# A vision tower on one core: pixels laid out in contiguous columns by GpSimd ahead of the patch convolution, with a new merge of the two streams

## Chip, cores and metric

One Trainium2 chip, one of its cores. The metric is the device time of one execution in microseconds (us), lower is better.

## What is computed

64 images of 3 x 224 x 224 go through a small vision tower. The part that the change touches is the first step, the patch convolution: 14 x 14 patches of 3 x 16 x 16 pixels, each multiplied by a 768 x 128 matrix.

```python
patches = x.reshape(B, 3, GRID, P, GRID, P)
patches = patches.transpose(0, 2, 4, 1, 3, 5).reshape(B, NPATCH, 3 * P * P)
tok = patches @ conv_w + conv_b
h = jnp.concatenate([cls, tok], axis=1) + pos_embed
for i in range(DEPTH):                      # 4 layers
    y = layernorm(h, ln1_w[i], ln1_b[i])
    # 8 heads of 16, softmax attention, projection
    h = h + (o @ proj_w[i] + proj_b[i])
    y = layernorm(h, ln2_w[i], ln2_b[i])
    y = jax.nn.gelu(y @ fc1_w[i] + fc1_b[i], approximate=False)
    h = h + (y @ fc2_w[i] + fc2_b[i])
```

Behind the tower (its final layer norm, a second class token) come a retention block, a mixture of 8 experts with two of them chosen per token, a linear attention with decay, and a second mixture of 8 experts. All of it is float32.

## The kernel before

**Tiling.** Features stand on the partitions, tokens on the free axis. Two images make a group of 2 x 198 = 396 columns. Two groups are in flight at a time, stream A and stream B, each with tiles and semaphores of its own (keysA, keysB and so on; psA and psB are four banks of PSUM each). A loop of 4 iterations holds 4 rounds each, and each round takes one group through the whole network in either stream: 4 x 4 x 2 groups of 2 images.

**Order of the work.** `stream()` writes down the operations of one stream with what each follows. `merged()` plans both streams: it goes through time with the durations of `TIMES` (latency, step and a weight called favour for each kind of operation), takes the operation that can start first, and among those of an engine that could start nearly as early the one with the highest priority. `AHEAD` lowers the priority of stream A, `LOAD_COUNTS` says how much a table load of ScalarE counts. The result, `ORDER`, is the fixed order in which TensorE, ScalarE and VectorE run; each engine issues strictly in order, with waits on semaphores in front. GpSimd and SyncE aren't planned: they go through `ORDER` and act where certain operations stand in it.

**Pixels.** `load_images` (L531) is issued by SyncE: 12 DMAs for a group, each 16 partitions (pixel rows of a patch) of one image, one channel and one of two halves of the patch's columns. 96 partitions hold 14 rows of 216 pixels; partitions 48 to 95 have the same rows, shifted by 8 pixels. They land in the arena, which lies over the high and low parts of the attention's keys (G.keys); the linear attention uses it too. In the loop SyncE loads a stream's next images once that stream's second linear residual is added, at the place of the gate of the second mixture (op "gate", n = 1).

**The convolution** (L763) is eight matmuls per image, each with a weight tile of 96 x 128 and 196 columns. The profile records a float32 matmul as two records. The columns of one matmul are the pixels j, j + 16, j + 32 and so on of a row, 64 bytes apart:

```python
for j in range(HALF):
    mm = pe.matmul(G.ps[:, i, 0:GRID * GRID], cw[:, j, :],
                   G.x[0:CK, i, :, j:j + PATCH * (GRID - 1) + 1:PATCH],
                   start=(j == 0), stop=(j == HALF - 1))
```

**What follows it.** VectorE adds the position embedding (conv_h, L1146), and LN and the attention's projections follow. At the place of a stream's second convolution (`("pe", "conv", NB - 1)`) GpSimd waits for it and then clears the keys: two memsets of 3168 columns (L1331, L1332) and four of 788 (L1337). ScalarE's first k_read of layer 0 (L1033) waits for the first of the six, VectorE's first k_low (L1173) for all of them. L1280 is a VectorE operation of the mixtures (term), L952 and L975 are their up and down matmuls, L944 is the gate and L965 turns the finished gates round for TensorE (gateT), L869 is the MLP's second matmul, L772 the LN's mean.

Of the kernel before, what the change touches and what calls it, by code (L numbers as in the profile page):

```python
# [20 lines left out]
BATCH, CH, IMG, PATCH, D = 64, 3, 224, 16, 128  # L21
# [4 lines left out]
NB = 2  # L26
# [61 lines left out]
class Group:  # L88
# [10 lines left out]
    "attn": {"av": (0.88, 0.81, 2345.2), "exp": (0.494, 0.381, -2500.4), "headsum": (0.501, 0.3, -4343.4),  # L99
        "o_read": (0.336, 0.215, -427.7), "o_scale": (0.351, 0.268, -1451.7), "proj": (0.5, 0.338,  # L100
        -2991.8), "proj_add": (0.417, 0.333, -1611), "rsum": (0.672, 0.593, 1635.5), "st": (0.539,
        0.422, -5941)},
    "conv": {"conv": (5.494, 5.315, -1166.8), "conv_h": (0.362, 0.302, -5659.9)},
    "linear": {"av": (0.88, 0.81, 1360.6), "decay": (1.037, 0.954, -6731.5), "floor": (0.57, 0.487, -4961),
        "k_scale": (0.565, 0.505, -3234.1), "norm": (0.831, 0.668, 3384.8), "o_read": (0.481, 0.381,
        -1364.1), "proj": (0.829, 0.665, -2906.4), "proj_add": (0.56, 0.483, -2958.5), "q_scale":
        (0.559, 0.499, -4672.5), "qk": (0.932, 0.769, -5216.9), "qk_square": (0.501, 0.401, -623.8),
        "rnorm": (1.181, 1.096, -4532.6), "st": (0.915, 0.771, -55.6), "v": (1.037, 0.873, -4365.6),
        "v_read": (0.597, 0.497, 53.8)},
    "ln_full": {"center": (0.847, 0.665, 1860), "center_read": (0.891, 0.761, -1491.9), "rstd": (1.081, 0.994,  # L110
        2923.1), "scale": (0.567, 0.484, -52.7), "stat": (0.829, 0.665, 4605)},
    "ln_h": {"rstd": (0.745, 0.658, 1391.3), "scale": (0.36, 0.268, 1109), "square": (0.36, 0.258, 1102.7),
        "stat": (0.5, 0.3, 579.9)},
    "ln_z": {"rstd": (1.082, 1.112, -1493.7), "scale": (0.567, 0.484, -2841.7), "square": (0.524, 0.423,
        2992), "stat": (0.829, 0.665, -4207.6)},
    "mlp": {"fc1": (0.498, 0.274, 1001.2), "fc2": (0.498, 0.335, 867.9), "fc2_add": (0.423, 0.363, -3700.4),
        "gelu": (0.743, 0.633, 3404.1)},
    "moe": {"acc": (0.57, 0.487, 5566.6), "ct_read": (0.495, 0.405, -2664.5), "down": (0.828, 0.665,
        -5471.5), "gap_exp": (0.206, 0.113, -620.5), "gate": (0.865, 0.721, -2275.2), "gateT": (0.35,
        0.179, -978.7), "gates": (2.551, 2.465, 2716.4), "hid_relu": (0.591, 0.475, -4467.4),  # L120
        "hid_tanh": (0.591, 0.473, -5670.9), "spread": (0.331, 0.167, 466.9), "spread_read": (0.501,
        0.381, 1032.8), "term": (0.629, 0.541, 2281.5), "top": (1.343, 1.272, -3038), "up": (0.828,
        0.665, -1637)},
    "moe0_out": {"affine": (0.704, 0.608, 1235.5), "out_add": (0.571, 0.511, 738.5), "rstd": (1.081, 0.994,
        268.3), "scale": (0.557, 0.497, -2236.8), "square": (0.532, 0.439, -1.4), "stat": (0.828, 0.665,
        2423), "sum_z": (0.57, 0.51, -4018.1)},
    "moe1_out": {"out_add": (0.563, 0.503, -1411.3), "out_read": (0.597, 0.497, -3479.1), "out_turn": (0.6,
        0.436, 2268)},
    "qkv": {"k_low": (0.62, 0.648, -2735.2), "k_read": (0.58, 0.605, -5005.3), "max": (0.969, 0.886,
        -2934.7), "max_parts": (0.564, 0.392, -3895.3), "max_rows": (0.519, 0.355, -2197.4), "q_read":  # L130
        (0.591, 0.473, -2186.6), "q_shift": (0.619, 0.537, -2153), "q_split": (1.025, 0.944, 2061.3),
        "qk": (0.828, 0.665, -5345.5), "smax": (0.584, 0.432, 2887.8), "v": (1.036, 0.792, 2984.2),
        "v_read": (0.597, 0.622, 2659.4)},
    "retention": {"av": (1.509, 1.347, -1774.1), "exp": (0.742, 0.642, -2130), "max": (0.56, 0.486, 1565.3),
        "max_parts": (0.388, 0.328, 21.2), "o_scale": (1.168, 1.093, 69.6), "probsum": (1.506, 1.344,
        3814.7), "q_read": (0.501, 0.381, -1378.3), "q_round": (0.367, 0.307, 934.5), "qk": (0.829,
        0.665, -5550.8), "rsum": (1.017, 0.914, 4153.1), "smax": (0.511, 0.35, -1657.1), "st": (1.461,
        1.298, -234), "v": (1.037, 0.873, -1525.4), "v_read": (0.597, 0.494, 5958.9)},
    "tower_out": {"tower_out": (0.689, 0.629, 2258.8)},
# [245 lines left out]
AHEAD = -57.2  # L385
LOAD_COUNTS = 0.021
# [40 lines left out]
def tower_kernel(nc, x, conv_w, pos_t, vecs, w_qk, w_v, w_v_pad, w_p, w_fc1, w_fc2, w_ret, w_lin, coef, gates, gate_b,  # L427
# [4 lines left out]
    with ExitStack() as ctx:  # L432
        def sb(name, shape, dt=F32):
            return ctx.enter_context(nc.sbuf_tensor(name, shape, dt))
# [43 lines left out]
        for g in range(NG):  # L478
# [10 lines left out]
            assert NB * GRID * XW <= 2 * KW  # L489
# [4 lines left out]
            G.q_parts = sb(f"q_parts{t}", [D, 4, NC], F32R)  # L494
            G.q = sb(f"q{t}", [D, 2, NC])
# [22 lines left out]
            G.x_in = sem(f"x_in_{t}")  # L518
            G.s = {n: sem(f"{n}_{t}") for n in NAMES}
            G.out_done = sem(f"out_done_{t}")  # L520
            assert G.out_done.num - G.x_in.num == len(NAMES) + 1
# [12 lines left out]

# [181 lines left out]

        with nc.Block() as block:
            @block.gpsimd
            def _(pool):
                for G in groups:  # L720
                    pool.sem_clear(G.x_in)

# [23 lines left out]
        with nc.Fori(0, ITERS) as it:  # L746
            with nc.Block() as block:

                @block.tensor
                def _(pe):  # L750
                    for g, (engine, op, i, _, _, kind, n, rnd, counts) in ORDER:
# [571 lines left out]
                def _(pool):  # L1323

                    for g, (engine, op, i, _, _, kind, _, rnd, counts) in ORDER:
                        if (engine, op, i) != ("pe", "conv", NB - 1):
                            continue
                        G, done = groups[g], counts.get("zeroed", 0)
                        pool.wait_ge(G.s["conv_psum"], counts.get("conv_psum", 0) + NB)
                        high, low = (G.keys[:, k * KW:(k + 1) * KW].bitcast(F32) for k in range(2))  # L1330
                        pool.memset(high, 0.0).then_inc(G.s["zeroed"], 1)  # L1331
# [93 lines left out]
```

## Time and profile before

| | |
|---|---|
| time, median of 3 runs | 7886.99 us (7881.01 to 7897.8) |
| the profiled execution | 7885.45 us |
| its span, first to last instruction | 7883.5 us |
| mean granted TensorE clock | 0.974 |
| DMA packets' time on queue q1 (loads) | 9.2% of 16 engines' span |

The span is divided into a prologue of 138 us (weights, constants, the first images) and four iterations. Within an iteration a round takes 478 us once the streams have settled; stream B is then ahead of A by 43 to 47 us. The page of the profile gives busy shares of engines, the groups of instructions and the chain that ended last; the timeline view gives single instructions, with the idle time of the engine before them and what ended it.

### The profile page before, as it was taken

To read this page: it belongs to the slowest core of one execution; us is meant where nothing else is said; L and a number is where in the kernel's file an instruction comes from. 1 tells how busy PE (TensorE), PEld (TensorE's weight loads), DVE (VectorE), ACT (ScalarE), POOL (GpSimd) and SP (SyncE) were. 2 spreads that over 40 slices of the span, in tenths; PEclk is the share of its full clock that TensorE was granted. 3 is DMA by queue.
4 is the path that set the end of the run, shared out by engine and by line. 5 is a ranking of instruction groups with operands and counts; after the bars stand their busy time and mean duration, and the time that the engine had idled before them with its cause. 6 is when DMAs were issued, how large, how long until landed. Compare 5 with 4: busy or idle time off the path is not lost. (4 is left out here: it accounts for less than half of the span.)

```text
span 7883.5 us, 118656 instructions
## 1 busy us (share of the span) xinstructions
PE 6932.9 (88%) x42852; PEld 4807.7 (61%) x42852; DVE 3943.7 (50%) x8532; ACT 5426.7 (69%) x11316; POOL 281.2 (4%) x204
## 2 busy tenths in 40 slices
PE   4899898989889899898888989989898898988989
PEld 3656656566565666656556565665656656566665
DVE  3636456364463635546355463644635546364553
ACT  1776767677576776767757577685775757677676
POOL 1000000000000000000000000000000000000000
PEclk9999999999999999999989999999998999999999
DMA  3011020200202002020010201102010020100202
GB/s 86 1 13 15 1 27 1 25 2 1 27 1 25 2 1 27 1 25 2 9 19 1 26 1 13 15 1 26 1 19 9 1 26 1 18 10 1 27 1 26
DMA packets 115836, 105.38 MB, mean 13 GB/s; under 512 B 8020, under 2 KB 113760, under 8 KB 114624
## 3 DMA queue, kind: packets, MB, share of 16 engines
q1 hardware_dynamic: 102240, 91.19, 9.2%
q10 hardware_dynamic: 13024, 6.49, 0.4%
q8 instruction: 367, 6.01, 0.3%
q14 instruction: 205, 1.68, 0.1%
HBM read 91.17 MB, written 6.49 MB: 12 GB/s over the span
## 5 line engine op out<-in xcount | busy, mean ns | idle before, releaser
L1103 ACT ACTIVATE workA<-psA,vec 128x396 f32<-128x396 f32 x768 | 448.0, 590 | 319.6 <-PE psA L952 310.5
L975 PE MATMUL psB<-workB,w 128*128 128x396 f32 x1536 | 642.5, 501 | 0.0
L975 PE MATMUL psA<-workA,w 128*128 128x396 f32 x1536 | 642.0, 504 | 0.0
L1103 ACT ACTIVATE workB<-psB,vec 128x396 f32<-128x396 f32 x768 | 443.7, 590 | 287.4 <-PE psB L952 282.6
L1050 ACT ACTIVATE workB<-psB 99x396 f32<-99x396 f32 x1024 | 485.9, 497 | 180.5 <-PE psB L830 170.6
L1050 ACT ACTIVATE workA<-psA 99x396 f32<-99x396 f32 x1024 | 482.8, 498 | 149.8 <-PE psA L830 137.8
L828 PE MATMUL psA<-q_partsA,keysA 128*99 128x198 f32 x2048 | 487.4, 282 | 109.7 <-ACT workA L1050 62.7
L828 PE MATMUL psB<-q_partsB,keysB 128*99 128x198 f32 x2048 | 498.7, 289 | 79.3 <-ACT workB L1050 65.9
L1181 DVE TENSOR_REDUCE negmA<-psA 99x4 f32<-99x788 f32 x512 | 480.1, 973 | 12.5 <-PE psA L804 9.7
L1181 DVE TENSOR_REDUCE negmB<-psB 99x4 f32<-99x788 f32 x512 | 477.7, 973 | 10.3 <-PE psB L804 5.4
L952 PE MATMUL psA<-workA,w 128*128 128x396 f32 x1024 | 436.7, 511 | 33.6 <-ACT workA L1103 32.3
L952 PE MATMUL psB<-workB,w 128*128 128x396 f32 x1024 | 430.1, 504 | 27.4 <-ACT workB L1103 15.9
L828 PEld LDWEIGHTS psA<-q_partsA,keysA 128*99 128x99 f32 x2048 | 337.3, 165 | 164.7 <-issue 105.1
L830 PE MATMUL psA<-q_partsA,keysA 128*99 128x198 f32 x2048 | 433.5, 256 | 0.0
L830 PE MATMUL psB<-q_partsB,keysB 128*99 128x198 f32 x2048 | 433.0, 257 | 0.0
L1280 DVE SCALAR_TENSOR_TENSOR workB<-psB,vec,qB 128x396 f32<-128x396 f32 x224 | 140.7, 628 | 575.1 <-PE psB L975 573.8
L828 PEld LDWEIGHTS psB<-q_partsB,keysB 128*99 128x99 f32 x2048 | 341.0, 167 | 122.1 <-issue 103.3
L975 PEld LDWEIGHTS psA<-workA,w 128*128 128x128 f32 x1536 | 289.3, 192 | 203.4 <-issue 22.3
L975 PEld LDWEIGHTS psB<-workB,w 128*128 128x128 f32 x1536 | 284.6, 190 | 201.6 <-issue 16.6
L1173 DVE SCALAR_TENSOR_TENSOR keysA<-psA,vec,keysA 16x394 fp32r<-16x394 f32 x512 | 319.2, 623 | 157.9 <-ACT keysA L1033 130.0
L804 PE MATMUL psA<-keysA,q_partsA 128*99 128x198 f32 x2048 | 316.2, 278 | 81.4 <-DVE negmA L1181 41.4
L1173 DVE SCALAR_TENSOR_TENSOR keysB<-psB,vec,keysB 16x394 fp32r<-16x394 f32 x512 | 319.1, 623 | 136.1 <-ACT keysB L1033 126.1
(374 smaller groups left out, 15345.1 us busy)
## 6 DMA issues: line engine op xcount, KB each, us to landing
arenaA<-in_x SPq DMA_DIRECT2D x204, 189.0 KB, 9.8
arenaB<-in_x SPq DMA_DIRECT2D x204, 189.0 KB, 9.6
w<-in_m_w SPq DMA_DIRECT2D x2, 2048.0 KB
out<-workB ACTq DMA_DIRECT2D x16, 198.0 KB
out<-workA ACTq DMA_DIRECT2D x16, 198.0 KB
w<-in_m_w SPq DMA_DIRECT2D x2, 1024.0 KB
wqk<-in_w_qk SPq DMA_DIRECT2D x1, 1024.0 KB
fc<-in_w_fc SPq DMA_DIRECT2D x2, 512.0 KB
```

The costliest lines, as they stand in the source:

```text
L804: mm = pe.matmul(G.ps[0:TT, (i * NB + b) % 4, qt * TOK:(qt + 1) * TOK], G.q_parts[:, i // 4, b * TOK + qt * TT:b * TOK + (qt + 1) * TT], G ...
L828: pe.matmul(o, G.k_high[:, 4 * grp + j, keys_of], G.q_parts[:, grp, b * TOK:(b + 1) * TOK], start=True, stop=False)
L830: mm = pe.matmul(o, G.k_low[:, 4 * grp + j, keys_of], G.q_parts[:, 2 + grp, b * TOK:(b + 1) * TOK], start=False, stop=True)
L952: pe.matmul(bank(G, r % 2), w1[n][:, i, :], src[:, :], start=True, stop=True)\
L975: pe.matmul(bank(G, 2 + e % 2), w2[n][:, i, :], G.hid[:, i % 4, :], start=(f == 0), stop=(f == ft - 1)).then_inc(S["down"], 1)
L1050: act.activation(G.ring[0:TT, i % RING, :], G.ps[0:TT, i % 2, 0:2 * TOK], ACT.Exp, scale=HD ** -0.5).then_inc(S["exp"], 1)
L1103: act.activation(G.hid[:, i % 4, :], bank(G, r % 2), ACT.Gelu_apprx_tanh if n == 0 else ACT.Relu, bias=v("m0_b1" if n == 0 else "m1_b1", i ...
L1173: dve.scalar_tensor_tensor(out=real(G.k_low[r, i, :]), in0=real(bank(G, 2 + i // 4)[r]), scalar=v("qk_b", 4 * n + 2 + i // 4)[r], in1=real ...
L1181: dve.tensor_reduce(G.negm[:, i], src, X, ALU.max, negate=True).then_inc(S["max"], 1)
L1280: dve.scalar_tensor_tensor(out=G.acc if i == 0 else G.sq, in0=bank(G, 2 + i % 2), scalar=v("m0_b2" if n == 0 else "m1_b2", i), in1=G.cb[:, ...
```

## The change

1. The arena's rows of pixels are 224 wide in place of 216 (the DMAs still write 216).
2. `spread_columns` is new. For each of the two images of a group GpSimd copies, for each of eight column positions j, the 196 pixels of the patches side by side: 96 partitions x 8 x 196. Image 0 goes to a new view of the tile q_parts, image 1 to the start of the arena, where image 0's pixels have been read. Each copy is awaited before the next.
3. It runs for both groups in a new block part before the loop, and in the loop at the place of each gate with n = 1, behind the wait for that stream's pixels.
4. The convolution reads these blocks. Its first wait, for the pixels, becomes a wait of each image for its copy.
5. `TIMES`, `AHEAD` and `LOAD_COUNTS` are new: the convolution's latency and step go from (5.494, 5.315) to (2.83, 2.66), all other durations stay, and all favours change. So `ORDER` changes for all engines.

```diff
-    "conv": {"conv": (5.494, 5.315, -1166.8), "conv_h": (0.362, 0.302, -5659.9)},
+    "conv": {"conv": (2.83, 2.66, -2611), "conv_h": (0.362, 0.302, -9811.4)},
...
-AHEAD = -57.2
-LOAD_COUNTS = 0.021
+AHEAD = -70
+LOAD_COUNTS = 0.093
...
-            G.x = G.arena[:, 0:NB * GRID * XW].rearrange("p (b y w) -> p b y w", b=NB, y=GRID)
+            G.x = G.arena[:, 0:NB * GRID * IMG].rearrange("p (b y w) -> p b y w", b=NB, y=GRID)
...
+            place = -(-nc.sbuf_base // 32) * 32
             G.q_parts = sb(f"q_parts{t}", [D, 4, NC], F32R)
+            spare = nc.alloc_sbuf_tensor_at(f"spare{t}", [D, 4 * NC], F32, offset=place)
+            G.x_cols = [home[0:CK, 0:HALF * GRID * GRID].rearrange("p (j s) -> p j s", j=HALF) for home in
+                        (spare, G.arena)]
...
-                        eng.dma_start(G.x[p:p + PATCH, b], src[:, :, half * HALF:half * HALF + XW]).then_inc(G.x_in, 16)
+                        eng.dma_start(G.x[p:p + PATCH, b, :, 0:XW], src[:, :, half * HALF:half * HALF + XW]).then_inc(G.x_in, 16)
...
+        def spread_columns(pool, G, loaded, done):
+
+            pool.wait_ge(G.x_in, loaded)
+            for b in range(NB):
+                src = G.x[0:CK, b].rearrange("p y (x r) -> p (y x) r", r=PATCH)[:, :, 0:HALF]
+                pool.tensor_copy(G.x_cols[b], src.rearrange("p s j -> p j s")).then_inc(G.columns, 1)
+                pool.wait_ge(G.columns, done + b + 1)
...
+            @block.gpsimd
+            def _(pool):
+                for G in groups:
+                    spread_columns(pool, G, XWAIT, 0)
...
                         if op == "conv":
+                            if rnd > 0:
+                                pe.wait_ge(G.columns, NB * (rnd - 1) + i + 1)
                             if rnd > 0 and i == 0:
-                                pe.wait_ge(G.x_in, XWAIT * rnd)
                                 pe.wait_ge(S["out_sb"], at["out_sb"])
                             for j in range(HALF):
                                 mm = pe.matmul(G.ps[:, i, 0:GRID * GRID], cw[:, j, :],
-                                               G.x[0:CK, i, :, j:j + PATCH * (GRID - 1) + 1:PATCH],
+                                               G.x_cols[i][:, j, :],
                                                start=(j == 0), stop=(j == HALF - 1))
...
-                    for g, (engine, op, i, _, _, kind, _, rnd, counts) in ORDER:
-                        if (engine, op, i) != ("pe", "conv", NB - 1):
-                            continue
+                    for g, (engine, op, i, _, _, kind, n, rnd, counts) in ORDER:
                         G, done = groups[g], counts.get("zeroed", 0)
+                        if (op, i) == ("conv", NB - 1):
...
+                        elif op == "gate" and n == 1:
+
+                            spread_columns(pool, G, XWAIT * (rnd + 1), NB * rnd)
```

## Rows read from the trace of the kernel before

**Rows 1.** The page: span, and busy time of each engine (part 1).

```profile
span 7883.5 us, 118656 instructions
PE 6932.9 (88%) x42852; PEld 4807.7 (61%) x42852; DVE 3943.7 (50%) x8532; ACT 5426.7 (69%) x11316; POOL 281.2 (4%) x204
```

**Rows 2.** Instructions of two lines: record durations, min/median/max in ns (L763 convolution, L869 MLP).

```profile
L763 PE MATMUL psA<-arenaA,cw x512: 493/510/581, 149.8 to 7432.7; 96*128 96x196 f32 x171
L869 PEld LDWEIGHTS psB<-workB,fc x512: 185/190/193, 218.2 to 7643.8; 128*128 128x128 f32 x171
L869 PE MATMUL psB<-workB,fc x512: 328/331/436, 218.4 to 7644.0; 128*128 128x198 f32 x171
```

**Rows 3.** Timeline about A's convolution; start us, duration us, engine, line, operation, [idle before].

```profile
1131.52 10.91 PE L763 MATMUL psA<-arenaA,cw 96*128 96x196 f32 x32
...
1137.13 0.36 DVE L1146 TENSOR_TENSOR hA<-psA,posb 128x196 f32<-128x196 f32 x1 [6.90 <-PE psA L763]
...
1142.25 0.83 PE L772 MATMUL psA<-workA,meanm 128*128 128x198 f32 x2
```

**Rows 4.** Timeline, TensorE, the eight records of an MLP product.

```profile
1167.19 1.52 PE L869 MATMUL psB<-workB,fc 128*128 128x198 f32 x8
```

**Rows 5.** Stretches behind convolutions; A:B us, then columns of this view's header, with PEclk.

```profile
core 0: us, PE busy (x) PEld busy (x) DVE busy (x) ACT busy (x) POOL busy (x), PEclk, DMA share, GB/s
...
1096.00:1099.00 3.00, 3.00 (x9) 2.02 (x9) 0.64 (x2) 1.54 (x5) 2.99 (x2) 0.56 0.02 6
...
1142.00:1143.00 1.00, 1.00 (x5) 0.94 (x4) 0.36 (x1) 0.14 (x1) 0.45 (x1) 0.50 0.00 0
```

**Rows 6.** Timeline, TensorE and VectorE, A's gate (L944) and B's convolution.

```profile
1081.71 0.86 PE L944 MATMUL psA<-wg,zA 128*99 128x8 f32 x8 [1.20 <-DVE zA L1154]
...
1084.56 5.55 PE L763 MATMUL psB<-arenaB,cw 96*128 96x196 f32 x16
...
1087.41 0.19 DVE L1273 TENSOR_TENSOR ccA<-lgA,ccA 99x32 bf16<-99x32 f32 x1
...
1090.24 5.64 PE L763 MATMUL psB<-arenaB,cw 96*128 96x196 f32 x16
...
1095.70 0.84 PE L772 MATMUL psB<-workB,meanm 128*128 128x198 f32 x2
```

**Rows 7.** Busy time in one steady round, columns as in rows 5.

```profile
1096.00:1574.00 478.00, 429.64 (x2670) 297.18 (x2670) 243.63 (x531) 340.70 (x708) 17.48 (x13) 0.98 0.09 11
```

**Rows 8.** Timeline, GpSimd: the clearing of B's keys, first and last of three.

```profile
1096.01 2.74 POOL L1331 MEMSET keysB<- 128x3168 f32 x1 [422.44 <-PE psB L763]
...
1101.49 3.41 POOL L1337 MEMSET keysB<- 32x788 f32 x4
```

**Rows 9.** Waits of SyncE ahead of the loop: total us, times, longest us.

```profile
SPq L705 <- DMA arenaB<-in_x: 15.2, 1, 15.2
```

**Rows 10.** Timeline, SyncE: loads of pixels as issued.

```profile
1033.63 6.23 SPq L531 DMA_DIRECT2D arenaB<-in_x  x12
...
1076.49 6.63 SPq L531 DMA_DIRECT2D arenaA<-in_x  x12
...
2028.24 6.92 SPq L531 DMA_DIRECT2D arenaA<-in_x  x12
```

**Rows 11.** A stretch at the end of A's load, columns as in rows 5.

```profile
1094.00:1096.00 2.00, 2.00 (x7) 1.85 (x7) 0.08 (x1) 0.00 (x0) 0.00 (x0) 0.50 0.78 145
```

**Rows 12.** Timeline, ScalarE: A's output leaves at the end of the first iteration.

```profile
2066.41 0.30 ACTq L1125 DMA_DIRECT2D out<-workA  x1
```

**Rows 13.** Groups by line: the largest of the table loads of ScalarE.

```profile
L999 ACT ACT_TABLE_LOAD x296 | 379.8, 1283 | 5.2
```

**Rows 14.** Timeline, VectorE: B's first k_low (L1173), and the term behind it.

```profile
1104.93 2.59 DVE L1173 SCALAR_TENSOR_TENSOR keysB<-psB,vec,keysB 16x394 fp32r<-16x394 f32 x4
...
1107.56 0.63 DVE L1280 SCALAR_TENSOR_TENSOR workA<-psA,vec,qA 128x396 f32<-128x396 f32 x1
```

**Rows 15.** Line 1337's instructions: who waited for them, us and times.

```profile
  DVE keysA L1173: 20.1, 12
```

More of the change, by code:

```diff
@@ L110 @@
[L110 to L138, printed above, removed]
@@ new lines @@
+    "ln_full": {"center": (0.847, 0.665, 4010.4), "center_read": (0.891, 0.761, 698.2), "rstd": (1.081, 0.994,
+        6009.6), "scale": (0.567, 0.484, -2224.4), "stat": (0.829, 0.665, 10802)},
+    "ln_h": {"rstd": (0.745, 0.658, 251.3), "scale": (0.36, 0.268, 1557.2), "square": (0.36, 0.258, 992),
+        "stat": (0.5, 0.3, 1577.9)},
+    "ln_z": {"rstd": (1.082, 1.112, -789.7), "scale": (0.567, 0.484, -3252.3), "square": (0.524, 0.423,
+        4141.8), "stat": (0.829, 0.665, -3023)},
+    "mlp": {"fc1": (0.498, 0.274, 430.6), "fc2": (0.498, 0.335, 312.2), "fc2_add": (0.423, 0.363, -3747.9),
+        "gelu": (0.743, 0.633, 5033.7)},
@@ new lines @@
+    "moe": {"acc": (0.57, 0.487, 8402.2), "ct_read": (0.495, 0.405, -5198.6), "down": (0.828, 0.665,
+        -5580.1), "gap_exp": (0.206, 0.113, -1985.6), "gate": (0.865, 0.721, -705.7), "gateT": (0.35,
+        0.179, -2331.3), "gates": (2.551, 2.465, 5800.7), "hid_relu": (0.591, 0.475, -5926.9),
+        "hid_tanh": (0.591, 0.473, -6506), "spread": (0.331, 0.167, 3037.6), "spread_read": (0.501,
+        0.381, 1648.3), "term": (0.629, 0.541, 3803.8), "top": (1.343, 1.272, -730.2), "up": (0.828,
+        0.665, -2008.1)},
@@ new lines @@
+    "moe0_out": {"affine": (0.704, 0.608, 2698.3), "out_add": (0.571, 0.511, -2016.8), "rstd": (1.081, 0.994,
+        -1922.8), "scale": (0.557, 0.497, -3971.1), "square": (0.532, 0.439, 132), "stat": (0.828,
+        0.665, -917.4), "sum_z": (0.57, 0.51, -6156)},
+    "moe1_out": {"out_add": (0.563, 0.503, -1505.8), "out_read": (0.597, 0.497, -3751.8), "out_turn": (0.6,
+        0.436, 3846)},
+    "qkv": {"k_low": (0.62, 0.648, -5784.5), "k_read": (0.58, 0.605, -8098.7), "max": (0.969, 0.886,
+        -5584.5), "max_parts": (0.564, 0.392, -5438.5), "max_rows": (0.519, 0.355, -4218.2), "q_read":
+        (0.591, 0.473, -5186.7), "q_shift": (0.619, 0.537, -4283.3), "q_split": (1.025, 0.944, 4090.2),
+        "qk": (0.828, 0.665, -4982), "smax": (0.584, 0.432, 3280.2), "v": (1.036, 0.792, 5117.4),
+        "v_read": (0.597, 0.622, 5045.2)},
@@ L140 @@
+    "tower_out": {"tower_out": (0.689, 0.629, 4473.6)},
 }
@@ L518, in tower_kernel @@
             G.x_in = sem(f"x_in_{t}")
+            G.columns = sem(f"columns_{t}")
             G.s = {n: sem(f"{n}_{t}") for n in NAMES}
             G.out_done = sem(f"out_done_{t}")
-            assert G.out_done.num - G.x_in.num == len(NAMES) + 1
+            assert G.out_done.num - G.x_in.num == len(NAMES) + 2
         s_load, s_fold, s_ps, s_const = sem("load"), sem("fold"), sem("fold_psum"), sem("const")
@@ L721, in _ @@
                     pool.sem_clear(G.x_in)
+                    pool.sem_clear(G.columns)
         def wait(eng, sem_, count):
@@ L1323, in _ @@
                 def _(pool):
-                    for g, (engine, op, i, _, _, kind, _, rnd, counts) in ORDER:
-                        if (engine, op, i) != ("pe", "conv", NB - 1):
-                            continue
+                    for g, (engine, op, i, _, _, kind, n, rnd, counts) in ORDER:
                         G, done = groups[g], counts.get("zeroed", 0)
-                        pool.wait_ge(G.s["conv_psum"], counts.get("conv_psum", 0) + NB)
-                        high, low = (G.keys[:, k * KW:(k + 1) * KW].bitcast(F32) for k in range(2))
-                        pool.memset(high, 0.0).then_inc(G.s["zeroed"], 1)
-                        pool.memset(low, 0.0).then_inc(G.s["zeroed"], 1)
-                        low = low.rearrange("p (t j b n) -> p t j b n", t=2, j=4, b=NB)
-                        for j in range(4):
-                            pool.wait_ge(G.s["zeroed"], done + 2 + j)
-                            pool.memset(low[32 * j:32 * j + 32, :, j, :, 1:TOK], 1.0).then_inc(G.s["zeroed"], 1)
-                        pool.wait_ge(G.s["zeroed"], done + 6)
+                        if (op, i) == ("conv", NB - 1):
+                            pool.wait_ge(G.s["conv_psum"], counts.get("conv_psum", 0) + NB)
+                            high, low = (G.keys[:, k * KW:(k + 1) * KW].bitcast(F32) for k in range(2))
+                            pool.memset(high, 0.0).then_inc(G.s["zeroed"], 1)
+                            pool.memset(low, 0.0).then_inc(G.s["zeroed"], 1)
+                            low = low.rearrange("p (t j b n) -> p t j b n", t=2, j=4, b=NB)
+                            for j in range(4):
+                                pool.wait_ge(G.s["zeroed"], done + 2 + j)
+                                pool.memset(low[32 * j:32 * j + 32, :, j, :, 1:TOK], 1.0).then_inc(G.s["zeroed"], 1)
+                            pool.wait_ge(G.s["zeroed"], done + 6)
+                        elif op == "gate" and n == 1:
+                            spread_columns(pool, G, XWAIT * (rnd + 1), NB * rnd)
                 @block.sync
```

29 lines of the change are left out of this document (17 added, 12 removed).

## The prediction

> **What bounds the kernel now.** I read the page first: TensorE is busy for 88% of the span, ScalarE for 69%, VectorE for 50%, GpSimd for 4% [rows 1]. Two streams of images (A and B) are merged so that one fills TensorE while the other waits, so what counts is time on TensorE's queue. The instructions of single lines come next: the patch convolution is 512 records a stream, of 510 ns for 196 columns, while the MLP's second product, which also changes weights at every matmul, runs 198 columns in 331 ns [rows 2]. Records overlap at their ends, so I take the rate from starts in the timeline. The convolution of one group of two images starts at 1131.52 and the next matmul at 1142.25: 10.73 us for 32 records, 335 ns each [rows 3]. Eight MLP records last 1.52 us [rows 4]; less the last one's own 0.33 us, over seven starts, that is 170 ns, or 168 for 196 columns. The one takes its columns 16 elements apart, the other side by side: half the rate, at the same count of columns.
>
> Next I looked at the granted clock around it. It falls to 0.50 (1.2 GHz) in the second half of each convolution and is still there behind it: in stream B from 1096 to 1099 the mean is 0.56 though the strided matmuls ended at 1095.7, in A the clock is still 0.50 from 1142 to 1143 [rows 3, 5]. The convolution itself hardly notices (5.55 us for the image at mostly full clock, 5.64 at half) [rows 6]: its bound is the read of the pixels.
>
> **What the change removes.** At 168 ns, 32 records take 5.4 us where 10.7 to 11.0 stood. There are 4 iterations of 4 rounds of 2 streams, so 32 such pairs: 32 x 5.35 = **171 us** off TensorE's queue. The weight loads beside it don't bound this: the MLP's own take 190 ns (PEld) and overlap, with a record every 168 ns [rows 2, 4].
>
> If the faster convolution keeps the clock up (over a whole steady round, most of it matmuls read side by side, the mean is 0.98 [rows 7]), the tails go too: 2.9 us at half clock behind B's, worth 1.4, and 0.75 us behind A's, worth 0.4; 1.8 us in each of the 12 rounds that have this pattern, **22 us**. Lower bound 0, upper bound twice that, as the starts of the iterations have a longer stretch of half clock.
>
> **What it exposes.** VectorE now stands still while a convolution runs (its wait of 6.90 us at 1137.13) [rows 3]; a shorter wait there is gain. But A's gate chain on VectorE, which ends at 1087.6 (1087.41 + 0.19), lies behind B's first image [rows 6]. With 2.7 us of cover that image would end at 1087.3, so this chain is just covered, and what follows it has less to hide behind. TensorE is idle for 48 of the 478 us of a steady round [rows 7], a tenth, although the other stream fills in; of time set free I let twice that share go idle, a fifth of the 171, **34 us**; bounds 0 and 80 (half of it, if the streams are bound by their own chains there).
>
> **What it adds on GpSimd.** Two copies per group, each 96 partitions x 1568 elements, read 16 elements apart. The trace has no copy on GpSimd. From below: the memset of 3168 elements takes 2.74 us, 0.87 ns each [rows 8], so 1.4 us. From above: three times that, 4.1 us, as a copy reads and writes and the strided read may halve its rate as it does TensorE's. I take **2.8 us**, twice the memset's rate, since the one strided row halves. A pair is then 5.6 us.
> The Trainium skill, "GPSIMD Engine Reference", section "Performance pitfalls for Q7 kernels", says that a read with steps over 8 bytes costs about 2.9 cycles per element in place of 1.9; with the 1.2 GHz of that page an estimate is 3.8 us a copy. By it the sum of the covered case would change by 2 us only, that of the first rival by about 25 us. No row shows it.
>
> Where do they lie? Before the loop, B's pair comes after B's pixels have landed: **+6 us**, once (A's pair lies beside B's load, on which SyncE waits 15.2 us after issuing it [rows 9]). In the loop B's pixels are asked for at 1033.63 and its convolution starts at 1084.56, A's at 1076.49 and 1131.52 [rows 3, 6, 10]. A load occupies the DMA engines for some 19 us: A's is still at work for part of 1094 to 1096, with a share of 0.78 [rows 11]. So columns are ready at 1033.6 + 19 + 5.6 = 1058 and 1076.5 + 19 + 5.6 = 1101, 26 and 30 us early. TensorE's new wait costs nothing, and nothing queues behind it. The copies at an iteration's end start at the latest 2028.24 + 19 and are done by 2053, before the last output leaves at 2066 [rows 10, 12]. SyncE's queue is untouched: the loads have the same rows of 864 bytes.
>
> **Sum of the covered case**, against the profiled run's 7885.5 us (span 7883.5; median of the runs 7887.0): 7885.5 - 171 - 22 + 34 + 6 = 7732, taken as **7730**. The merge made anew shifts every engine's order, for which no row has a price. What it could win or lose is in the rows: the largest of the groups of table loads is 296 of 1.28 us, 380 us of ScalarE [rows 13], and TensorE's 48 idle us a round. A merge that changes 3 us of these 48 in each of 16 rounds moves the time by 48 us either way; zero is taken. Own range of this case 7665 to 7790.
>
> **Rival 1: GpSimd's queue turns round on the keys.** GpSimd goes through the merged order: at a stream's gate of the second MoE it now waits for that stream's pixels and copies, at the second convolution it clears that stream's keys. In the trace A's gate (1081.71) is ahead of B's convolution (1084.56, 1090.24) [rows 6]. If that holds, B's clearing is queued behind A's copies: A's pixels land at 1095.5, the pair ends at 1101.2, and the six memsets need 8.9 us more (1096.01 to 1104.90 now [rows 8]), so 1110.1. VectorE's first k_low of B waits for the last of them: it starts at 1104.93 today, 0.03 us behind the memset [rows 8, 14], and with faster convolutions it would be due at about 1099. So it comes 5.2 us later than now where it should come 5.8 us earlier, and VectorE is strictly in order, so A's terms of the MoE stand behind it (1107.56) [rows 14], and through them A's down matmuls; ScalarE's k_read waits for the first memset, until 1104. A's matmuls already fed cover perhaps 4.5 of these 11 us, some six up or down products of 0.67 us (a 396-column product is four times 168 ns). Price 12 rounds x 6.5 = 78: **7810**, own range 7770 to 7870. For it: today's order, and that A's k_low already waits for this memset (20.1 us in 12 times) [rows 15], so GpSimd is not slack there. Against it: the gate precedes by 2.9 us only, and all phases move in a new merge; a gate 6 us later goes behind B's second convolution, one 10 us earlier has its pixels in time. Then there is no such stall.
>
> **Rival 2, slower: slow strided copies in that same place.** With t for one copy, the rounds of rival 1 lose (2t - 5.6) + 6.5 us against the covered case, less what A's work covers. The covered case is 155 us ahead of today; 12 x (6.5 + 2t - 5.6) + 2t = 160 gives t = 5.9 us, 3.8 ns per element, over four times the memset's rate. At 8 us a copy it gives 7810 + 12 x 10.4 + 10 = **7945**. Against it: no row has GpSimd so slow; covered copies of even 12 us would do no harm.
>
> **Rival 3: it doesn't do what it says.** If 335 ns were the price of 96 rows with new weights each time and not of the stride, TensorE gains nothing, only the prologue is added: **7892**. Against it: the MLP pays the same weight loads at 168 ns. The same result comes from a merge that is worse by all that is gained.
>
> **How the numbers follow.** Covered case 0.48; rival 1 0.33; rival 2 0.08; rival 3 0.05; a merge that is better still, below 7665, 0.06. The likeliest gives 7730. The range takes the covered case and most of rival 1 and leaves about 2 in 10 outside: 7665 to 7850. A measurement can tell about 0.2% (16 us) from no change. Slower by more than that: rival 2 and a little of rival 3, 0.09. Within it: most of rival 3 and the end of rival 1, 0.06. Faster 0.85.
>
> **What would show it.** Records of the convolution at 166 to 168 ns start to start, a pair in 5.4 us; records of about 330 ns in place of 510; granted clock over 0.98, from 0.974. GpSimd's copies: their duration, and whether a pair stands ahead of B's memsets. If it does, VectorE waits before k_low of B on GpSimd, for some 10 us, 12 times. The prediction is wrong below if the clock or the merge gives more than a round's 3 us, wrong above if those waits stand there or if the wait on the columns appears on TensorE.

## The result, and the profile after

The changed kernel takes 7899.87 us in the median (7891.49 to 7910.08), the kernel before 7882.61 us beside it: ratio **1.0019**, 95% interval 1.0011 to 1.0027. So nothing was gained, where some 155 us had been forecast: the kernel is 0.2% slower, by more than the interval, and the time lies outside the range that was given.

The page of the changed kernel, span and busy times:

```profile
span 7898.1 us, 118768 instructions
...
PE 6792.7 (86%) x42852; PEld 4712.7 (60%) x42852; DVE 4002.2 (51%) x8532; ACT 5444.0 (69%) x11324; POOL 478.8 (6%) x272
```

TensorE has 140 us less work than in [rows 1], and the span is 14.6 us longer. GpSimd's work rose by 198 us. The convolution, by its line (L784 now; record durations in ns), did what was asked:

```profile
L784 PE MATMUL psB<-spareB,cw x256: 329/329/696, 146.9 to 7388.3; 96*128 96x196 f32 x128
```

329 ns where [rows 2] have 510. The timeline of TensorE in the same round as [rows 6], from A's gate (L965) through B's two images to the next matmul:

```profile
1085.68 0.86 PE L965 MATMUL psA<-wg,zA 128*99 128x8 f32 x8 [1.20 <-DVE zA L1175]
...
1088.53 2.89 PE L784 MATMUL psB<-spareB,cw 96*128 96x196 f32 x16
...
1091.81 2.88 PE L784 MATMUL psB<-arenaB,cw 96*128 96x196 f32 x16
...
1094.71 0.50 PE L793 MATMUL psB<-workB,meanm 128*128 128x198 f32 x2
```

Sixteen records last 2.89 us: less the last one's own 0.33, over fifteen starts, 171 ns each. B's two images and what stands between them take 6.2 us where [rows 6] have 11.1. The clock stays at full, too. But A's gate is still ahead of B's convolution by 2.9 us, to the digit as before, and so GpSimd's queue, by its timeline, is this:

```profile
1102.61 2.84 POOL L546 COPY spareA<-arenaA 96x1568 f32<-96x1568 f32 x1 [39.35 <-DMA arenaA<-in_x]
1105.51 2.80 POOL L546 COPY arenaA<-arenaA 96x1568 f32<-96x1568 f32 x1
1108.37 2.74 POOL L1352 MEMSET keysB<- 128x3168 f32 x1
1111.05 2.75 POOL L1353 MEMSET keysB<- 128x3168 f32 x1
1113.86 3.17 POOL L1358 MEMSET keysB<- 32x788 f32 x4
```

A's two copies stand ahead of the clearing of B's keys. B's second image had left TensorE at 1094.7; its keys are cleared from 1108.37 to 1117.03. SyncE had issued A's load at 1080.45:

```profile
1080.45 6.35 SPq L537 DMA_DIRECT2D arenaA<-in_x  x12
```

so the pixels were there 22.2 us after that. Behind the clearing stand ScalarE (k_read, L1054), VectorE (k_low, L1194), and TensorE's first product of B's heads (L825):

```profile
1111.15 2.40 ACT L1054 ACTIVATE keysB<-psB,vec 32x394 fp32r<-32x394 f32 x4 [10.15 <-POOL keysB L1352]
...
1114.31 0.96 PE L825 MATMUL psB<-keysB,q_partsB 128*99 128x198 f32 x4 [9.57 <-ACT vaB L1059]
...
1117.05 1.27 DVE L1194 SCALAR_TENSOR_TENSOR keysB<-psB,vec,keysB 16x394 fp32r<-16x394 f32 x2 [14.99 <-POOL keysB L1358]
```

The brackets are the idle time of each engine: 10.15, 9.57 and 14.99 us. In the view of waits (total us, times, longest us) those of VectorE and ScalarE for B's clearing stand 12 times, in the three later rounds of each of four iterations, as said in rival 1:

```profile
DVE keysB L1194 <- POOL keysB L1358: 163.3, 12, 15.3
...
ACT keysB L1054 <- POOL keysB L1352: 114.9, 12, 10.5
...
DVE keysA L1194 <- POOL keysA L1358: 20.1, 12, 1.7
```

The third row is the wait of [rows 15], unchanged. What B's wait does to TensorE and its clock is in the stretches of the same round (columns in the first line):

```profile
core 0: us, PE busy (x) PEld busy (x) DVE busy (x) ACT busy (x) POOL busy (x), PEclk, DMA share, GB/s
...
1088.00:1095.00 7.00, 6.68 (x41) 5.93 (x40) 2.82 (x16) 2.40 (x7) 0.00 (x0) 1.00 1.15 117
...
1095.00:1103.00 8.00, 8.00 (x33) 5.04 (x32) 3.44 (x8) 5.27 (x12) 0.39 (x1) 1.00 0.91 109
...
1103.00:1111.00 8.00, 1.74 (x6) 0.67 (x4) 0.00 (x0) 0.00 (x0) 7.88 (x3) 0.86 0.00 0
...
1111.00:1117.00 6.00, 2.69 (x7) 1.84 (x8) 0.00 (x0) 5.26 (x10) 5.77 (x6) 0.50 0.00 0
```

TensorE works for 1.74 of the 8 us in which both others stand, and then runs at 0.50 of its clock (1.2 GHz) from 1111 to 1117, when work is there again. A whole round takes 480.7 us, against 478 in [rows 7], at a mean of 0.99 against 0.98, and its TensorE work is 10.4 us less:

```profile
1108.40:1589.10 480.70, 419.24 (x2667) 289.98 (x2667) 246.31 (x530) 340.77 (x708) 29.09 (x17) 0.99 0.09 11
```

Over the span the mean clock is 0.980, before it was 0.974.

### The profile page after: what moved, and what is told of

The parts are those of the page before. It is cut to its first block and busy times, and to the rows that moved or that the text cites. A ratio compares the mean times of both kernels' runs of the same rounds, so it can differ in the third digit from the quotient of the medians.

```text
span 7898.1 us, 118768 instructions
## 1 busy us (share of the span) xinstructions
PE 6792.7 (86%) x42852; PEld 4712.7 (60%) x42852; DVE 4002.2 (51%) x8532; ACT 5444.0 (69%) x11324; POOL 478.8 (6%) x272
## 5 line engine op out<-in xcount | busy, mean ns | idle before, releaser
L996 PE MATMUL psA<-workA,w 128*128 128x396 f32 x1536 | 656.3, 513 | 0.6 <-DVE workA L1301 0.5
L825 PE MATMUL psB<-keysB,q_partsB 128*99 128x198 f32 x2048 | 319.6, 280 | 194.2 <-ACT vaB L1059 132.0
L1194 DVE SCALAR_TENSOR_TENSOR keysB<-psB,vec,keysB 16x394 fp32r<-16x394 f32 x512 | 319.3, 624 | 296.3 <-POOL keysB L1358 163.3
L973 PE MATMUL psA<-workA,w 128*128 128x396 f32 x1024 | 439.0, 513 | 28.3 <-ACT workA L1124 27.9
L1301 DVE SCALAR_TENSOR_TENSOR workB<-psB,vec,qB 128x396 f32<-128x396 f32 x224 | 140.7, 628 | 573.7 <-PE psB L996 571.2
L546 POOL COPY spareB<-arenaB 96x1568 f32<-96x1568 f32 x17 | 48.7, 2865 | 6202.5 <-DMA arenaB<-in_x 6202.5
```

The lines of the kernel that those rows point to most:

```text
L825: mm = pe.matmul(G.ps[0:TT, (i * NB + b) % 4, qt * TOK:(qt + 1) * TOK], G.q_parts[:, i // 4, b * TOK + qt * TT:b * TOK + (qt + 1) * TT], G ...
L973: pe.matmul(bank(G, r % 2), w1[n][:, i, :], src[:, :], start=True, stop=True)\
L996: pe.matmul(bank(G, 2 + e % 2), w2[n][:, i, :], G.hid[:, i % 4, :], start=(f == 0), stop=(f == ft - 1)).then_inc(S["down"], 1)
L1194: dve.scalar_tensor_tensor(out=real(G.k_low[r, i, :]), in0=real(bank(G, 2 + i // 4)[r]), scalar=v("qk_b", 4 * n + 2 + i // 4)[r], in1=real ...
L1301: dve.scalar_tensor_tensor(out=G.acc if i == 0 else G.sq, in0=bank(G, 2 + i % 2), scalar=v("m0_b2" if n == 0 else "m1_b2", i), in1=G.cb[:, ...
```

## The experiments

Ratios are to the kernel before, timed beside each. 0.001 is 7.9 us.

### 1. The same copies, in another place

**First theory:** the gain is there and is lost again because B's keys are cleared behind A's copies. **Rivals:** the new merge lost it; or the convolution's time had been cover for other chains, so there was no gain to lose. Four kernels cross the two merges with the place of A's copies. In the diffs `...` stands for lines left out; where an experiment makes more or fewer copies, the counts that TensorE waits for were changed to match, which the diffs don't show.

```diff
+                    later = []
                     for g, (engine, op, i, _, _, kind, n, rnd, counts) in ORDER:
...
                             pool.wait_ge(G.s["zeroed"], done + 6)
+                            while g == 1 and later:
+                                spread_columns(pool, *later.pop(0))
                         elif op == "gate" and n == 1:
-                            spread_columns(pool, G, XWAIT * (rnd + 1), NB * rnd)
+                            if g == 0:
+                                later.append((G, XWAIT * (rnd + 1), NB * rnd))
+                            else:
+                                spread_columns(pool, G, XWAIT * (rnd + 1), NB * rnd)
+                    while later:
+                        spread_columns(pool, *later.pop(0))
```

> The changed kernel with one thing moved: GpSimd does stream A's copies behind the clearing of stream B's keys, not ahead of it (the orders of TensorE, ScalarE and VectorE are the changed kernel's). Theory (the whole gain is eaten by B's keys being cleared behind A's copies): the 10.2 us wait of ScalarE and the 15 us wait of VectorE on GpSimd go, 12 times; with the 9.6 us of idle TensorE in the wait's shadow, less a little, the time falls by about 11 to 13 us in each of 12 rounds, to 7740 to 7770. Rival (the new order or a loss of cover ate the gain, the wait lies beside other work): within 20 us of 7900.

Measured: 7792.86 us, ratio **0.9870** (0.9855 to 0.9885). Only GpSimd's order differs; those of TensorE, ScalarE and VectorE are the same.

The changed kernel with the old merge:

```diff
-    "conv": {"conv": (2.83, 2.66, -2611), "conv_h": (0.362, 0.302, -9811.4)},
+    "conv": {"conv": (5.494, 5.315, -1166.8), "conv_h": (0.362, 0.302, -5659.9)},
...
-AHEAD = -70
-LOAD_COUNTS = 0.093
+AHEAD = -57.2
+LOAD_COUNTS = 0.021
```

> The changed kernel with the times, favours and weights of the kernel before, so its merged order, but with the contiguous columns and GpSimd's copies in their place. Theory of the wait: in the kernel before, A's gate is ahead of B's convolution too, so the same wait stands here 12 times, and the time is 7880 to 7920. Rival (the new merge is what lost the time): 7760 or below.

Measured: 7913.81 us, 1.0022 (1.0013 to 1.0031).

The new merge in the kernel before, so the same lines with their signs turned round and nothing else of the change:

> The kernel before, strided convolution and no copies, with the new merge alone. The planner's durations are then too short for the convolution. Theory of the wait: the orders differ little in worth, 7870 to 7920. Rival (the new merge is bad by itself): over 7990.

Measured: 7879.24 us, 0.9976 (0.9967 to 0.9986).

The old merge with A's copies behind, so the first two diffs together:

> The old merged order with contiguous columns, and A's copies moved behind B's clearing. Theory of the wait: within 25 us of the same move in the new merge, so 7740 to 7790. Rival (the merge decides): apart from it by over 60 us.

Measured: 7795.64 us, 0.9872 (0.9857 to 0.9887).

**What follows.** Moving the copies is worth 0.0149 in the new merge and 0.0150 in the old. Between the merges the difference is 0.0003 and 0.0002 with copies, well inside the intervals; in the kernel before, the new merge gains 0.0024 (19 us). The merge is out as a cause of the loss. The place of two copies costs 0.0149 x 7883 = 117 us, 9.8 us in each of 12 rounds. With them behind, ScalarE doesn't wait for GpSimd any more, and VectorE's wait in B is down from 163.3 us to A's size:

```profile
DVE keysB L1194 <- POOL keysB L1359: 20.0, 12, 1.7
```

It fell short of the 7740 to 7770 that I had put down, though: 0.9870 of 7883 us is 7780, and the covered case of the prediction was 7730. Something else took about 50 us. The kernel with the old merge, 7796 us, lies just above its range of 7740 to 7790, and 3 us from its counterpart.

### 2. What the copies still cost

The same round in the trace with the copies behind: GpSimd's second copy for A, VectorE's term (L1301, one input in PSUM), two additions of the mixture on VectorE (L1306, both inputs in SBUF), and TensorE's next product of B's heads:

```profile
1095.32 2.83 POOL L546 COPY arenaA<-arenaA 96x1568 f32<-96x1568 f32 x1
...
1094.99 0.63 DVE L1301 SCALAR_TENSOR_TENSOR workA<-psA,vec,qA 128x396 f32<-128x396 f32 x1
...
1095.65 2.94 DVE L1306 TENSOR_TENSOR q_bfA<-q_bfA,workA 128x396 f32<-128x396 f32 x1
...
1101.79 0.57 DVE L1306 TENSOR_TENSOR q_bfA<-q_bfA,workA 128x396 f32<-128x396 f32 x1
...
1101.91 0.59 PE L825 MATMUL psB<-keysB,q_partsB 128*99 128x198 f32 x4 [3.60 <-DVE keysB L1194]
```

The addition that meets the copy takes 2.94 us, the other 0.57; it ends 0.44 us after the copy does, as if it had only then been let through. Of the 448 additions of this line, 42 are over 0.45 us longer than the median, each under a copy, together by 77 us. In the kernel before there was none. **Second theory:** VectorE's instructions of this kind stand for as long as a GpSimd instruction runs. Then short copies must help. **Rival:** they have slack.

The Trainium skill, "GPSIMD Engine Reference", section "Key points", says that GpSimd shares its SBUF interfaces with VectorE, with contention for VectorE's instructions in a 2-port mode or with two SBUF inputs. The trace agrees: L1306 has two SBUF inputs and takes 2.94 us, and the L1301 beside it, which reads PSUM, takes its 0.63 us under copies as well.

With the copies behind the clearing, each in eight pieces:

```diff
-                pool.tensor_copy(G.x_cols[b], src.rearrange("p s j -> p j s")).then_inc(G.columns, 1)
-                pool.wait_ge(G.columns, done + b + 1)
+                src = src.rearrange("p s j -> p j s")
+                for j in range(HALF):
+                    pool.tensor_copy(G.x_cols[b][:, j, :], src[:, j, :]).then_inc(G.columns, 1)
+                pool.wait_ge(G.columns, done + HALF * (b + 1))
```

> A's copies behind B's clearing, and each copy of 1568 elements made as eight of 196 (one column position each). Second theory (VectorE's additions of two tiles in SBUF, L1306, that meet a GpSimd copy stand until that copy ends: 42 of them lost 77 us in the trace with the copies behind): with eight short copies one stands for 0.4 us at most, the lengthened ones go, and the time falls from about 7793 by 30 to 70 us. Rival (those additions have slack, or GpSimd keeps its turn over a row of instructions): within 15 us of 7793; overhead of the short instructions makes a pair longer than 5.7 us.

Measured: 7744.33 us, **0.9814** (0.9801 to 0.9827): 44 us off. The row of GpSimd, and the same addition and product:

```profile
1097.29 3.02 POOL L548 COPY arenaA<-arenaA 96x196 f32<-96x196 f32 x6
...
1096.77 0.89 DVE L1308 TENSOR_TENSOR q_bfA<-q_bfA,workA 128x396 f32<-128x396 f32 x1
...
1100.98 0.59 PE L827 MATMUL psB<-keysB,q_partsB 128*99 128x198 f32 x4 [1.53 <-DVE keysB L1196]
```

The addition takes 0.89 us, though an image's copies are longer, 3.92 in place of 2.83 us. No addition of this line is over 0.45 us longer than the median any more. TensorE stands 1.53 us ahead of the product in place of 3.60, and the clock of the profiled runs, whole copies first, then pieces, is higher:

```profile
core 0: 7784.8 us, clock 0.983
```

```profile
core 0: 7746.9 us, clock 0.988
```

0.005 of 7747 is 39 us of full clock that is granted again, near the whole 44 us. So the held additions seem to cost their time largely through the lower clock that comes with TensorE's longer idle stretches. How much is the hold itself and how much the clock is not shown: no run separates them.

The pieces in their old place, so the last diff in the changed kernel:

> The changed kernel with its copies in eight pieces each, in their old place ahead of B's clearing. The wait of ScalarE and VectorE for the clearing stays (it starts when the pixels have landed, plus the pair), and lengthened additions were 55 us, most of them of B and away from that wait: 7850 to 7895. Rival (the split alone removes all): below 7800.

Measured: 7921.05 us, 1.0040 (1.0025 to 1.0055), 17 us slower than whole copies there. The held additions (33 in the changed kernel's trace, for 55 us) are gone there too, and the time went up: the pair of copies ahead of the clearing takes 7.4 us, not 5.7. That is 20 us in 12 rounds, of the 33 by which VectorE's wait grew (163.3 us with whole copies):

```profile
DVE keysB L1196 <- POOL keysB L1360: 196.5, 12, 16.9
```

My bound was too low; I had not charged the pieces' overhead to the place where it is exposed. The rest of the longer wait is not explained. In their old place the pieces' 17 us loss is no more than the longer pair costs, so freeing 55 us of held additions gained nothing there: pieces help only where the copies are covered.

No copies at all. GpSimd only waits for the pixels (for A's behind the clearing), the rows are 216 wide again, and the convolution reads pixels as they landed, so the kernel leaves out the layout and its values are not the reference's:

```diff
-                                pe.wait_ge(G.columns, NB * (rnd - 1) + i + 1)
+                                pe.wait_ge(G.x_in, XWAIT * rnd)
...
-                                               G.x_cols[i][:, j, :],
+                                               G.x[0:CK, i].rearrange("p y w -> p (y w)")[:, j * GRID * GRID:(j + 1) * GRID * GRID],
```

> The changed kernel's merge and its contiguous convolution, with no GpSimd copies at all: the convolution reads 8 x 196 pixels side by side as they landed, so its values are of other pixels than the reference's. This is the change with its price taken away. If queue and held additions are all that the copies cost, it equals the split copies behind the clearing, within 15 us, 7720 to 7760. If much of the forecast gain was never there (cover lost, clock), it lies above 7770.

Measured: 7723.58 us, **0.9792** (0.9777 to 0.9807). This is the gain with the price of the copies taken away, 2.1%, 164 us; the split copies are 17 us from it by the ratios, 2 more than I had allowed, with intervals that overlap. Its clock:

```profile
core 0: 7716.0 us, clock 0.989
```

Each whole copy made twice, behind the clearing:

```diff
-                pool.tensor_copy(G.x_cols[b], src.rearrange("p s j -> p j s")).then_inc(G.columns, 1)
-                pool.wait_ge(G.columns, done + b + 1)
+                for k in range(2):
+                    pool.tensor_copy(G.x_cols[b], src.rearrange("p s j -> p j s")).then_inc(G.columns, 1)
+                    pool.wait_ge(G.columns, done + 2 * b + k + 1)
```

> A's copies behind B's clearing, each copy of 1568 elements made twice in a row. Theory of the held additions: the twofold exposure doubles what they lose, so plus 40 to 80 us over about 7793. Rival (copies behind the clearing are covered): within 15 us of 7793, since the columns are ready over 20 us early either way.

Measured: 7865.04 us, 0.9973 (0.9962 to 0.9984). That is 0.0103 or 81 us over the single copies by the ratios (72 between the medians, which stand beside different runs of the kernel before). 76 additions of L1306 (L1307 there) were held in its trace, for 145 us. So copies that nobody waits for still cost over 1 us of the kernel's time each (64 more of them in the loop), and the rival, that they are covered, is out. The clock is lower here too, 0.977.

### 3. Short clearing as well

With the copies in eight pieces behind the clearing, the two long memsets in eight pieces each:

```diff
-                            pool.memset(high, 0.0).then_inc(G.s["zeroed"], 1)
-                            pool.memset(low, 0.0).then_inc(G.s["zeroed"], 1)
+                            for part, last in ((high, 1), (low, 2)):
+                                for k in range(8):
+                                    c = KW // 8
+                                    mi = pool.memset(part[:, k * c:(k + 1) * c], 0.0)
+                                mi.then_inc(G.s["zeroed"], 1)
```

> Copies behind the clearing and in eight pieces, and the two memsets of 3168 columns in eight pieces of 396 each as well. In the trace with split copies, 44 us of VectorE work still stands under those memsets (L1185, L1166, L1169, L1177 of that kernel), 40 instructions held, and k_low waits 20 us in each stream for the end of the clearing. Theory of the held instructions: with short pieces VectorE gets in between; at the starts of the iterations it is on the path, so 10 to 30 us less than the kernel with split copies (about 7744), if the pieces don't make the clearing longer than 9.4 us by over 1 us. Rival (the clearing is hidden, or is longer in pieces and k_low waits more): no gain or up to 20 us slower.

Measured: 7788.87 us, 0.9868 (0.9853 to 0.9883): 43 us slower than the split copies alone, against the theory as I had put it, and beyond the 20 us of its rival. GpSimd's memsets, VectorE's cast of q (L1185), which they meet, and TensorE's product behind:

```profile
1087.27 5.98 POOL L1358 MEMSET keysB<- 128x396 f32 x16 [28.62 <-PE psB L786]
...
1092.14 1.32 DVE L1185 CAST q_partsB<-qB 128x396 fp32r<-128x396 f32 x1 [0.83 <-ACT qB L1046]
...
1104.25 0.66 PE L827 MATMUL psB<-keysB,q_partsB 128*99 128x198 f32 x4 [2.10 <-DVE keysB L1196]
```

The memsets and the cast in the kernel with whole memsets:

```profile
1084.55 2.74 POOL L1355 MEMSET keysB<- 128x3168 f32 x1 [28.87 <-PE psB L786]
1087.23 2.75 POOL L1356 MEMSET keysB<- 128x3168 f32 x1
...
1089.43 0.77 DVE L1185 CAST q_partsB<-qB 128x396 fp32r<-128x396 f32 x1 [0.83 <-ACT qB L1046]
```

A row of short memsets does not let the cast in. In both kernels the cast starts 4.9 us behind the start of the clearing and ends 0.2 us behind the end of these memsets, at 1093.25 here and at 1089.98 there; it takes 1.32 us and not 0.77 because the row of short ones is 0.5 us longer. Casts of this line are held in 32 places for 37 us together, with whole memsets in 24 for 23 us. TensorE then stands for 2.10 us ahead of B's product, where with whole memsets it was 1.53. That is half a microsecond; but behind it the clock falls in this round, and with whole memsets it doesn't. The stretches behind that product, with split memsets and then with whole ones (columns as before; the clock is the third number from the end):

```profile
1104.00:1107.00 3.00, 2.75 (x8) 1.70 (x9) 2.75 (x4) 0.59 (x1) 0.48 (x2) 0.61 0.00 0
```

```profile
1101.00:1104.00 3.00, 2.77 (x16) 1.96 (x17) 2.97 (x5) 1.09 (x2) 0.21 (x1) 1.00 0.00 0
```

The same was there with whole copies behind the clearing, after 3.60 us of idle TensorE:

```profile
1102.00:1106.00 4.00, 4.00 (x17) 2.73 (x18) 3.17 (x5) 1.09 (x2) 0.00 (x0) 0.61 0.01 4
```

Over the span the clock is 0.981 with split memsets, 0.988 with whole ones. 0.007 of 7747 is 54 us at full clock not granted, more than the 43 us lost, as not all of it is in front of busy matmuls. That the clock is most of the loss is argued from this, not shown by a run; nor is it shown that the half microsecond brings its fall.

Four pieces of two column positions in place of eight, with whole memsets:

```diff
-                for j in range(HALF):
-                    pool.tensor_copy(G.x_cols[b][:, j, :], src[:, j, :]).then_inc(G.columns, 1)
-                pool.wait_ge(G.columns, done + HALF * (b + 1))
+                for j in range(0, HALF, 2):
+                    pool.tensor_copy(G.x_cols[b][:, j:j + 2, :], src[:, j:j + 2, :]).then_inc(G.columns, 1)
+                pool.wait_ge(G.columns, done + 4 * (b + 1))
```

> Copies behind the clearing, each in four pieces of 392 elements (two column positions). The hold of one VectorE addition is at most 0.75 us in place of 0.5, the pair is shorter by the overhead of 8 instructions of about 0.15 us. Theory of the held instructions: between the whole copies (about 7793) and eight pieces (7744), near the latter, 7740 to 7760. Rival (the gain of eight pieces came from their number or timing and not from the hold): at the whole copies' time, over 7775.

Measured: 7731.63 us, **0.9803** (0.9789 to 0.9816). An image's four pieces take 3.60 us and less overhead than eight:

```profile
1089.02 3.60 POOL L548 COPY arenaA<-arenaA 96x392 f32<-96x392 f32 x4
```

This is better than the 7740 to 7760 that I expected, and within 9 us of no copies at all; eight pieces were 17 us from it by the ratios. The intervals of all three overlap, so neither the step from eight pieces to four nor what four still cost is clear of noise.

### 4. A version that beats both

VectorE's wait for the last of six memsets ([rows 15]) can be finer: each of the first four k_low needs the memset of its own 32 rows only.

```diff
-                            if n == 0 and i == 0:
-                                dve.wait_ge(S["zeroed"], at["zeroed"])
+                            if n == 0 and i < 4:
+                                dve.wait_ge(S["zeroed"], at["zeroed"] - 3 + i)
```

> Copies in four pieces behind the clearing, and VectorE's first four k_low of layer 0 wait each for the memset of its own head's rows, no longer all for the last of the six. In every trace so far k_low stands 1.7 us for the last memset 12 times in A, and 12 times in B where the copies are behind (40 us of VectorE, with TensorE's first products of two heads idle behind it). Theory (that wait is on the path and each us of idle TensorE there can bring a lower clock): 15 to 45 us below the four pieces alone (7732). Rival (it has slack): within 12 us.

Measured, with the four pieces: 7720.65 us, **0.9777** (0.9763 to 0.9790).

> The kernel before with only that finer wait of k_low. There it stands 1.7 us in 12 places (stream A), 20 us in all. Theory: 5 to 20 us below the kernel before. Rival: no difference (within 0.1%), as the slower convolution leaves slack.

Measured: 7878.69 us, 0.9981 (0.9972 to 0.9990). By the ratios this wait was worth 20 us and 15 us in the two kernels. The second is clear of the interval. The first is so only just, and its medians, beside different runs of the kernel before, are 11 us apart, which is the rival's "within 12 us". That the new version beats the kernel before by 2.2% is clear, and so is that it beats the changed one.

## Why the prediction was wrong

**What the change removes: right in sum.** The covered case without its 6 us ahead of the loop was 7885.5 - 171 - 22 + 34 = 7726, 0.9798 of the profiled run. The kernel without copies has 0.9792. The record's rate was forecast at 168 ns and is 171, so nothing else of TensorE's bound the convolution. That the three terms (matmuls, clock tails, lost cover) are each right isn't shown; the runs hold their sum only, and the 34 us of lost cover were a guess. One reading behind it is off by its own numbers: the chain of A's gate ends at 1087.6 and the shorter image would at 1087.3, so the chain sticks out by 0.3 us and isn't "just covered".

**The copy's own time: right.** 2.8 us was taken; the shortest take 2.80, and the mean is 2.9 to 3.1, by tile. The estimate from the Trainium skill, "GPSIMD Engine Reference", section "Performance pitfalls for Q7 kernels", was 3.8 us, which is more than this copy needs: the longest took 3.3.

**"TensorE's new wait costs nothing": right**, and that was the trap. I had shown that the columns are ready 26 and 30 us early and let that stand for the copies' cost. Their consumer did not wait. What was queued behind them on GpSimd did: the half sentence that came with it, "nothing queues behind it", is false by 12 waits of up to 15.3 us.

**The choice between the covered case and rival 1: the step that failed.** The covered case charged nothing for the copies' place in GpSimd's queue within the loop, and that place cost 117 us. Rival 1 described the stall to the engine, the instruction and the count of 12, and the only evidence on it that I had, the order of A's gate and B's convolution, spoke for it. I gave it 0.33 and the covered case 0.48, because all phases could move in a new merge. They didn't: the gate stands 2.9 us ahead of the convolution before and after, and between the merges no difference shows in either place of the copies. The prediction's last sentence had named these waits as the sign of being wrong.

**Its price: undersized, 6.5 us a round where 9.8 was measured.** Two terms of it. A's pixels are there 22.2 us after SyncE begins to issue the load, not 19, which I had read from the share of the DMA engines (B's are there after 19.6; B's output leaves during A's, which no run tests as the cause). So k_low starts at 1117.05, 31.4 us behind A's gate, where 28.4 was worked out. And A's work covered little: I had k_read on ScalarE wait "until 1104", but it stands in order as well, in front of A's activations, so TensorE had 1.74 us of work in 8, where 4.5 in 11 were assumed. The fall of the clock behind that stall was not in the sum at all.

**The held additions: missing.** "Copies of even 12 us would do no harm" where they are covered was wrong. Covered copies cost 0.0078 of the time whole (0.9870 against 0.9792), 62 us, 0.0011 in four pieces. The Trainium skill's "GPSIMD Engine Reference", from which I had taken the figure for strides, names this contention in "Key points", and I left it out of the sum.

Together that is 7726 + 117 for the place + 62 for covered copies (the 6 ahead of the loop are among them) = 7905, where 7900 was measured. This is no test of its own: 117 and 62 are differences between the same runs, and their sum comes near because 7726 was near the kernel without copies. How the loss divides depends on the path, too. With eight pieces the place is worth 0.0226, 178 us (1.0040 against 0.9814), and in the old place pieces gain nothing. So the place is shown to cost 117 us or more, and the held additions cost their 62 only once that stall is gone.

Rival 2's equation, done again, gives copies of 5.7 us and not 5.9 as the point of no gain. Measured, nothing is gained with 2.8 us already, since the stall was undersized and the held additions weren't in it.

## What to carry to other kernels

Work given to an idle engine has three prices, and its consumer's wait is only one: ask what stands behind it in that engine's queue, and whom that keeps waiting; and ask which instructions of other engines can't run beside it. If the queue's order is what decides, take the order of the trace as it is unless something shows that it moves. Where one engine's instructions hold another's, many short ones may let the other in between, as copies did here and memsets did not; but short ones take longer together, so they belong where nobody waits for them.

## What the runs showed that was not expected

VectorE's additions of two SBUF tiles are held for the whole of a GpSimd copy: 2.94 us for 0.57. Pieces of 196 or 392 elements let them in between (0.89 us), though each piece adds 0.14 to 0.19 us (3.92 and 3.60 us for an image, against 2.83). Short memsets in a row, in contrast, do not let a VectorE cast in: it ends 0.2 us behind the last of sixteen, as it does behind one of two long ones. And the clock went with the small stalls: 0.983 with whole copies and 3.60 us of idle TensorE ahead of a product, 0.988 with pieces and 1.53 us, 0.981 with split memsets and 2.10 us. A small stall may so cost more than its own length; which of them brings the lower clock, no run here isolates.
